# The layer-norm mean folded into the up weights, and another order of loads, in the first phase of a two-phase kernel

## The chip, the cores and the metric

The kernel runs on one core of one Trainium2 chip. The metric is the device time of one execution in microseconds (us); the number given for a kernel is the median of several runs. The engines are named as the profile names them: PE (TensorE, its weight loads apart as PEld), DVE (VectorE), ACT (ScalarE), POOL (GpSimd) and SP (SyncE, which here only issues transfers). They run beside each other and wait for each other on semaphores.

## The reference, cut to what matters

`x` is 8 x 512 x 256 in fp32. It is normalised over its last axis to `xn`. A linear-attention branch makes `s` from `xn`, a two-layer transformer stack makes `f` from `xn`, and the output is `x + s * silu(f)`. The change touches only the stack. One of its two layers:

```python
def _layer(x, wqkv, qs, ksc, wo, lg, lb, w1, b1, w2, b2):
    h = shift_token(x)            # upper half of the channels from one token earlier
    q, k, v = split(h @ wqkv)     # 8 heads of 64
    ...                           # l2norm, rotary, local attention over 128-token windows
    x = x + o @ wo
    h = shift_token(x)
    mu = h.mean(-1, keepdims=True)
    var = h.var(-1, keepdims=True)
    h = (h - mu) / jnp.sqrt(var + 1e-05) * lg + lb
    h = h @ w1 + b1
    a, g = jnp.split(h, 2, axis=-1)
    h = a * jax.nn.gelu(g, approximate=False)
    x = x + h @ w2 + b2
```

## The kernel before, in words

`program` runs two phases one after the other, each with its own block of the five engine programs. `ffn_phase` computes the stack, and writes `xn` (transposed) and `silu(f)` to scratch in DRAM; `delta_phase` reads them and makes the output. The change is in `ffn_phase` alone.

`ffn_phase` has a start and a loop. Each engine has its own program, in the order in which it is written; nothing but semaphores sets the order between engines. All tiles hold channels on the 128 partitions (two chunks, `c` = 0 and 1, of the 256 channels) and the 512 tokens of one batch in the columns. The loop runs over the 8 batches and inside it over the 2 layers, so its body is passed through 16 times.

The start. SP issues the load of the first `x` and then eleven loads of constants and weights, all counted on one semaphore, `loaded` (L184 to L186), in the reverse order of the list: the small ones, then `w2`, `w1`, `wo`, `wqkv`. PE, DVE and ACT wait for all of them (L563, L371, L268). PE then multiplies the raw up weights `w1` by the norm's shift `lb` (88 passes with one column, L575), which gives the bias that goes into `b1`; POOL after that scales `w1` by the norm's gain `lg` (L223). DVE makes the rotary table (L374), adds the bias (L382), and then normalises the first `x` (L388 to L402, with one square root on ACT, L287); PE transposes the result (L583), and ACT copies it to `xT` (L278).

The loop body of one layer on PE: the q, k and v projections (L611, L597), the transposes of q and k (L629), scores, transposes of the probabilities and products with v (L645, L655, L670), the output projection (L694), the mean of the residual over the channels by a matmul with a matrix of 1/256 (L709), the up projection (L727) in six row tiles `m` with two parts each, the variance by the same matrix (L715) between the up tiles `m` = 0 and `m` = 1, and the down projection (L742). On DVE, between them: the residual (L513) into `xT`, the subtraction of the mean (L519) into `xc`, the reciprocal of the deviation (L524), and three operations for each up tile (L544, L545, L532). ACT squares `xc` (L349), takes the square root of the variance (L353), and makes the gelu (L360). The up projection reads `xc`, that is, the residual with its mean taken off, so its first two matmuls wait on `xc_rdy` (L726), one chunk each.

An fp32 matmul stands in the trace as two records, called passes here: the up projection's 352 matmuls are 704 passes.

## Time and profile before

| what | value |
|---|---|
| median of 3 runs | 3958.3 us (3954.27 to 3963.62) |
| the profiled execution, its own time | 3960.21 us |
| span of that execution, first to last instruction | 3958.3 us |
| mean granted TensorE clock | 0.964 |
| start of `ffn_phase`, up to the first pass of the loop | 64.02 us |
| the loop of `ffn_phase`, 16 passes through the body | 64 to 1657 us |
| `delta_phase` | from 1662 us on |
| PE busy, share of the span | 89% |

The profiled execution's own time is 1.9 us over its span, and within the three runs shown. A row of the timeline gives a start, a duration, an engine, a line, what is written from what, and in brackets how long the engine sat idle before it and what ended that. Durations of PE are modelled at their ends: passes that follow each other start closer together than a single one lasts. The share of busy time says little alone, since the start, the loop and the second phase have different limits; the rows below are therefore from single stretches.

### The profile page before, as it was taken

To read this page: it belongs to the slowest core of one execution; us is meant where nothing else is said; L and a number is where in the kernel's file an instruction comes from. 1 tells how busy PE (TensorE), PEld (TensorE's weight loads), DVE (VectorE), ACT (ScalarE), POOL (GpSimd) and SP (SyncE) were. 2 spreads that over 40 slices of the span, in tenths; PEclk is the share of its full clock that TensorE was granted. 3 is DMA by queue.
4 is the path that set the end of the run, shared out by engine and by line. 5 is a ranking of instruction groups with operands and counts; after the bars stand their busy time and mean duration, and the time that the engine had idled before them with its cause. 6 is when DMAs were issued, how large, how long until landed. Compare 5 with 4: busy or idle time off the path is not lost.

```text
span 3958.3 us, 89534 instructions
## 1 busy us (share of the span) xinstructions
PE 3522.2 (89%) x31126; PEld 2213.1 (56%) x31126; DVE 2832.3 (72%) x6346; ACT 2006.0 (51%) x4602; POOL 1713.3 (43%) x1635
## 2 busy tenths in 40 slices
PE   5999999999999999668899889899898898998986
PEld 3444444444444444335666666666666666666665
DVE  3666666666666666467888887888878878878861
ACT  1444444444444444344655665656555656565552
POOL 2323232323222222135555565555656555646441
PEclk9999999999999999878999999999999999999986
DMA  2000000000000000111111111111111112111110
GB/s 115 1 17 0 16 0 16 0 16 0 16 0 16 0 16 0 52 39 29 35 27 31 42 35 34 45 22 43 35 22 49 37 25 45 30 43 33 21 42 6
DMA packets 299001, 104.16 MB, mean 26 GB/s; under 512 B 273265, under 2 KB 286833, under 8 KB 297841
## 3 DMA queue, kind: packets, MB, share of 16 engines
q1 hardware_dynamic: 298624, 99.33, 10.2%
q8 instruction: 214, 3.51, 0.4%
q14 instruction: 163, 1.33, 0.1%
HBM read 73.87 MB, written 25.95 MB: 25 GB/s over the span
## 4 chain that ended last, share of the span: by engine, by line
PE 24%; DVE 13%; ACT 8%; issue 8%; POOL 2%; DMA 2%; SPq 1%; DVEq 0%; POOLq 0%; ACTq 0%
DVE d_acc L1565 4%; PE d_ps L1967 3%; PE d_ps L2085 3%; PE d_ps L2104 3%; PE d_ps L1929 3%; PE d_ps L1893 2%; PE d_ps L2070 2%; DVE d_m L1576 1%; ACT d_on L1389 1%; DVE d_AT L1614 1%; POOL d_qk L1181 1%; PE d_ps L1946 1%; PE d_ps L1938 1%; ACT d_acc L1311 1%; PE d_ps L2080 1%
## 5 line engine op out<-in xcount | busy, mean ns | idle before, releaser
L242 POOL TENSOR_TENSOR f_qk<-f_m 128x512 f32<-128x512 f32 x128 | 162.9, 1273 | 786.1 <-DVE f_m L440 786.1
L1565 DVE SCALAR_TENSOR_TENSOR d_acc<-d_ps,d_cw,d_acc 128x511 f32<-128x511 f32 (+2 forms) x594 | 438.8, 744 | 63.5 <-ACT d_acc L1311 49.5
L1893 PE MATMUL d_ps<-d_xnT,d_wqkv 128*128 128x512 f32 x792 | 407.8, 641 | 10.2 <-DVE d_acc L1565 10.2
L256 POOL TENSOR_TENSOR f_pr<-f_pr,f_rinv 128x512 f32<-128x512 f32 (+1 forms) x256 | 238.2, 933 | 223.1 <-DVE f_rinv L494 223.1
L727 PE MATMUL f_ps<-f_m,f_w 128*128 128x512 f32 (+1 forms) x704 | 308.5, 594 | 14.5 <-DVE f_m L519 14.5
L338 ACT ACTIVATE f_pr<-f_sm,f_nb,f_qsc 128x256 f32<-128x256 f32 (+1 forms) x512 | 288.9, 565 | 63.4 <-DVE f_nb L477 59.7
L1346 ACT ACTIVATE d_m<-d_qk 128x512 f32<-128x512 f32 x130 | 81.6, 628 | 405.4 <-POOL d_qk L1181 405.4
L1186 POOL TENSOR_TENSOR d_rn<-d_ss,d_mhalf 128x8 f32<-128x8 f32 x129 | 222.6, 1726 | 142.4 <-DVE d_ss L1586 141.3
L1227 POOL TENSOR_TENSOR d_on<-d_on,d_gsb 128x1024 f32<-128x1024 f32 x32 | 75.5, 2359 | 443.2 <-ACT d_on L1389 411.8
L727 PEld LDWEIGHTS f_ps<-f_m,f_w 128*128 128x128 f32 (+1 forms) x704 | 131.3, 188 | 188.9 <-issue 185.0
L471 DVE CUSTOM_DVE_ANT_0 f_sm<-f_ps,f_mask 128x256 f32<-128x256 f32 (+1 forms) x512 | 189.2, 406 | 63.4 <-PE f_ps L645 53.3
L611 PE MATMUL f_ps<-f_wqkv,f_xT 128*128 128x512 f32 x512 | 230.5, 599 | 4.3 <-ACT f_xT L278 4.3
L1181 POOL TENSOR_TENSOR d_qk<-d_m 128x512 f32<-128x512 f32 x130 | 164.7, 1267 | 157.3 <-DVE d_m L1576 145.5
L1311 ACT ACTIVATE d_acc<-d_ps,d_cw 128x512 f32<-128x512 f32 x198 | 152.4, 771 | 148.5 <-PE d_ps L1893 147.4
L1929 PE MATMUL d_ps<-d_lm,d_tri 128*128 128x512 f32 x258 | 147.1, 653 | 77.4 <-DVE d_AT L1614 75.9
L1893 PEld LDWEIGHTS d_ps<-d_xnT,d_wqkv 128*128 128x128 f32 x792 | 143.5, 198 | 125.0 <-issue 104.0
L1594 DVE TENSOR_TENSOR d_kbg<-d_qk,d_coef 128x256 f32<-128x256 f32 x256 | 191.9, 788 | 3.0 <-POOL d_qk L1189 1.5
L304 ACT ACTIVATE f_sq<-f_ps 128x512 f32<-128x512 f32 x128 | 75.9, 596 | 229.0 <-DVE f_m L440 217.7
L1602 DVE TENSOR_TENSOR d_em<-d_ex,d_mshift 128x508 f32<-128x508 f32 x128 | 104.3, 815 | 114.1 <-ACT d_ex L1353 114.1
L645 PE MATMUL f_ps<-f_kT,f_qT 64*128 64x256 f32 (+1 forms) x1024 | 157.8, 395 | 26.4 <-DVE f_nb L477 13.9
L1576 DVE TENSOR_TENSOR d_m<-d_ps,d_rope 128x512 f32<-128x512 f32 x260 | 167.0, 684 | 19.7 <-PE d_ps L1908 19.0
L1171 POOL TENSOR_TENSOR d_lm<-d_tri,d_la 128x512 f32<-128x512 f32 x129 | 157.2, 1219 | 44.6 <-DVE d_coef L1555 33.3
(214 smaller groups left out, 8833.2 us busy)
## 6 DMA issues: line engine op xcount, KB each, us to landing
d_wqkv<-in_dwqkv SPq DMA_DIRECT2D x33, 768.0 KB, 4.2
blocks_scratch<-d_LT SPq DMA_DIRECT2D x128, 64.0 KB, 2.0
d_T<-inverse_scratch SPq DMA_DIRECT2D x128, 64.0 KB, 2.2
f_xin<-in_x SPq DMA_DIRECT2D x9, 512.0 KB, 4.4
d_xnT<-xnT_scratch SPq DMA_DIRECT2D x9, 512.0 KB, 4.9
xnT_scratch<-f_xT SPq DMA_DIRECT2D x8, 512.0 KB, 3.5
gate_scratch<-f_gate SPq DMA_DIRECT2D x8, 512.0 KB, 2.6
d_xnG<-xnT_scratch SPq DMA_DIRECT2D x8, 512.0 KB, 3.4
```

Of the source, the lines that this page charges most:

```text
L256: nc.gpsimd.tensor_tensor(pu, pu, rinv[:, w, h:h + 2].rearrange("p (j o) -> p j o", o=1) .to_broadcast([P, 2, 2 * P - k0]), ALU.mult).then ...
L338: nc.scalar.activation(pr[:, u % NPR, j, k0:], sm[:, u % NSM, j, k0:], ACT.Exp, bias=nb[:, u % NSM, j:j + 1], scale=qsc[:, 0, w, h:h + 1], ...
L611: last = mm(ps[:, n % 4, :], shifted(c, w * P, (w + 1) * P), wqkv[:, l, c, part * INNER:(part + 1) * INNER], start=c == 0, stop=c == KC - 1)
L727: last = mm(ps[:P if m < FULL else BOTH, UP_BANK[m % 3] + part, :], w1[:, l, c, up_columns(part, m)], xc[:, c, :], start=c == 0, stop=c == ...
L1181: tt(qk[:, c % 2, :, :].rearrange("p a n -> p (a n)"), m1[:, :], m2[:, :], ALU.add).then_inc(qk_rdy, 1)
L1186: tt(rn[:, :], ss[:, :], mhalf[:, 0:2 * GH], ALU.pow).then_inc(rn_rdy, 1)
L1311: A(acc[:, n % 2, :], ps[:, CV_BANK[n], :], ACT.Identity, bias=cw[:, X, s * CT + t, TAPS:TAPS + 1], scale=cw[:, X, s * CT + t, TAPS - 1:TA ...
L1565: V.scalar_tensor_tensor(out=a[:, k:], in0=ps[:, CV_BANK[n], 0:T - k], scalar=cw[:, X, s * CT + t, TAPS - 1 - k:TAPS - k], in1=a[:, k:], o ...
L1576: V.tensor_tensor(m[:, :].rearrange("p (h a i) -> p h a i", h=2 * GH, a=2), src[:, :, e:e + 1, :].to_broadcast([P, 2 * GH, 2, DH // 2]), r ...
L1594: V.tensor_tensor(hd(kbg[:, k, :]), hd(qk[:, c % 2, 1, :]), heads(coef[:, name, c, s * GH:(s + 1) * GH]), ALU.mult).then_inc(kbg_rdy, 1)
L1893: last = mm(ps[:, CV_BANK[n], :], wqkv[:, X, k, t * P:(t + 1) * P], xnT[:, k, :], start=k == 0, stop=k == KC - 1)
L1929: mm(ps[:, 6, :], tri[:, AFTER, :], lm[:, :, :].rearrange("p h t -> p (h t)"), start=True, stop=True).then_inc(e_ps, 1)
```

## The change

Four things, all in `ffn_phase`.

- The mean's subtraction is linear, so it can be put into the weights: (h - mean(h)) W = h (W - mean over the channels of W), with W the gained weights lg * w1. At the start, DVE scales the matrix of 1/256 by the gain (`lgm`, L405 of the changed file), PE multiplies it with the raw `w1` in six pieces (L604), and DVE writes `w1 * lg - that` back into `w1` (L416). POOL's scaling is gone. In the loop the up projection reads `xT` itself (`shifted(c, 0, T)`) and has no wait for `xc`. DVE still makes `xc`, for the variance.
- The loads: the small ones and `w1` go first, on `loaded`; `wqkv` after them on `wqkv_in`, `wo` and `w2` last on `late_in`. PE waits for `wqkv_in` ahead of the loop and for `late_in` inside it ahead of the output projection.
- DVE normalises the first `x` ahead of its wait for `loaded`, and ACT takes the square root for it ahead of its own.
- `gm_rdy` and `am_rdy` become one semaphore, `um_rdy`, that counts both; `rst_rdy` becomes part of `x1_rdy`.

```diff
-    loads = [(wqkv, io["wqkv"]), (wo, io["wo"]), (w1, io["w1"]), (w2, io["w2"]), (b1, io["b1"]), (vecs, io["vecs"]),
-             (scales, io["scales"]), (trig, io["trig"]), (ident, io["ident"]), (mask, io["mask"]), (mean_w, io["mean_w"])]
+    loads = [(vecs, io["vecs"]), (ident, io["ident"]), (mean_w, io["mean_w"]), (scales, io["scales"]), (trig, io["trig"]),
+             (b1, io["b1"]), (mask, io["mask"]), (w1, io["w1"])]
...
+    UP_PARTS = [(l, t0, min(t0 + T, W1C)) for l in range(LAYERS) for t0 in range(0, W1C, T)]
+    MEAN_BANK = (0, 1, 4, 5, 6, 0)
+    MEANS = 1 + 4 * LAYERS + LAYERS * KC
+    BIASED = MEANS + 2
...
-        for dst, src in loads[::-1]:
+        for dst, src in loads:
             sp.dma_start(flat(dst), src).then_inc(loaded, 16)
+        sp.dma_start(flat(wqkv), io["wqkv"]).then_inc(wqkv_in, 16)
+        sp.dma_start(flat(wo), io["wo"]).then_inc(late_in, 16)
+        sp.dma_start(flat(w2), io["w2"]).then_inc(late_in, 16)
...
-        pool.wait_ge(b1_ps, 1 + 1)
-        for l in range(LAYERS):
-            for c in range(KC):
-                nc.gpsimd.tensor_tensor(w1[:, l, c, :], w1[:, l, c, :], vecs[:, l, 0, c:c + 1].to_broadcast([P, W1C]),
-                                        ALU.mult).then_inc(zw_rdy, 1)
...
+        for l in range(LAYERS):
+            for c in range(KC):
+                nc.vector.tensor_scalar(lgm[:, l, c, :], mean_w[:, :], vecs[:, l, 0, c:c + 1], None,
+                                        ALU.mult).then_inc(rope_rdy, 1)
...
+        for i, (l, t0, t1) in enumerate(UP_PARTS):
+            dve.wait_ge(b1_ps, 1 + 1 + i + 1)
+            for c in range(KC):
+                nc.vector.scalar_tensor_tensor(out=w1[:, l, c, t0:t1], in0=w1[:, l, c, t0:t1], scalar=vecs[:, l, 0, c:c + 1],
+                                               in1=ps[:, MEAN_BANK[i], 0:t1 - t0], op0=ALU.mult,
+                                               op1=ALU.subtract).then_inc(rope_rdy, 1)
...
         transpose_xn(0)
+        pe.wait_ge(rope_rdy, 1 + MEANS)
+        for i, (l, t0, t1) in enumerate(UP_PARTS):
+            if i == 5:
+                pe.wait_ge(rope_rdy, 1 + BIASED + KC)
+            for c in range(KC):
+                last = mm(ps[:, MEAN_BANK[i], 0:t1 - t0], lgm[:, l, c, :], w1[:, l, c, t0:t1], start=c == 0, stop=c == KC - 1)
+            last.then_inc(b1_ps, 1)
+        pe.wait_ge(rope_rdy, 1 + BIASED + len(UP_PARTS) * KC)
+        pe.wait_ge(wqkv_in, 1 + 16)
...
+                pe.wait_ge(late_in, 1 + 32)
                 pe.wait_ge(oT_rdy, 1 + it * NT + NT - 1)
...
-                pe.wait_ge(zw_rdy, WEIGHED)
                 for m in range(HM):
...
-                            if m == 0 and part == 0:
-                                pe.wait_ge(xc_rdy, 1 + it * KC + c + 1)
                             last = mm(ps[:P if m < FULL else BOTH, UP_BANK[m % 3] + part, :], w1[:, l, c, up_columns(part, m)],
-                                      xc[:, c, :], start=c == 0, stop=c == KC - 1)
+                                      shifted(c, 0, T), start=c == 0, stop=c == KC - 1)
```

The order on PE at the start. Before, from the wait for the loads to the first matmul of the loop (`f_w` is here `w1`, `f_vecs` holds `lb`, `f_xnorm` the normalised `x`):

```order
L575 MATMUL f_ps<-f_vecs,f_w 128x1 [waits f_loaded]
...
L575 MATMUL f_ps<-f_vecs,f_w 128x1 x10
L583 MATMUL f_ps<-f_ident,f_xnorm 128x128 [waits f_xn_rdy]
L583 MATMUL f_ps<-f_ident,f_xnorm 128x128 x7
L587 UNCONDITIONAL_BRANCH
L587 BRANCH_PREFETCH_HINT
L587 ISA
L611 MATMUL f_ps<-f_wqkv,f_xT 128x512 [waits f_xT_rdy]
```

After, the same stretch (`f_m` in the pieces of L604 is `lgm`, which lies in that buffer):

```order
L587 MATMUL f_ps<-f_vecs,f_w 128x1 x10
L595 MATMUL f_ps<-f_ident,f_xnorm 128x128 [waits f_xn_rdy]
L595 MATMUL f_ps<-f_ident,f_xnorm 128x128 x7
L604 MATMUL f_ps<-f_w,f_m 128x512 [waits f_rope_rdy]
L604 MATMUL f_ps<-f_w,f_m 128x512 x3
L604 MATMUL f_ps<-f_w,f_m 128x384 x2
L604 MATMUL f_ps<-f_w,f_m 128x512 x4
L604 MATMUL f_ps<-f_w,f_m 128x384 [waits f_rope_rdy]
L604 MATMUL f_ps<-f_w,f_m 128x384
L608 UNCONDITIONAL_BRANCH [waits f_wqkv_in,f_rope_rdy]
L608 BRANCH_PREFETCH_HINT
L632 MATMUL f_ps<-f_wqkv,f_xT 128x512 [waits f_xT_rdy]
```

Twelve matmuls and the wait for DVE's last write into `w1` now stand between the transposes and the loop, and the branch into the loop carries that wait.

The order on PE in the loop body, from the mean to the second up tile. Before (`f_m` in L727 is `xc`, in L715 its square):

```order
L709 MATMUL f_ps<-f_xT,f_mean_w 128x512 [waits f_x1_rdy]
...
L727 MATMUL f_ps<-f_m,f_w 128x512 [waits f_xc_rdy,f_zw_rdy]
L727 MATMUL f_ps<-f_m,f_w 128x512 [waits f_xc_rdy]
L727 MATMUL f_ps<-f_m,f_w 128x512 x2
L715 MATMUL f_ps<-f_m,f_mean_w 128x512 [waits f_xsq_rdy] x2
L727 MATMUL f_ps<-f_m,f_w 128x512 x8
```

After:

```order
L731 MATMUL f_ps<-f_xT,f_mean_w 128x512 [waits f_x1_rdy] x2
L746 MATMUL f_ps<-f_xT,f_w 128x512 x4
L736 REGISTER_ALU
L737 MATMUL f_ps<-f_m,f_mean_w 128x512 [waits f_xsq_rdy]
L736 REGISTER_ALU
L737 MATMUL f_ps<-f_m,f_mean_w 128x512 [waits f_xsq_rdy]
L746 MATMUL f_ps<-f_xT,f_w 128x512 x8
```

The four matmuls of the first up tile stand at the same place, with no wait; the variance behind them keeps its wait.

## Rows read from the trace of the kernel before

**Rows 1.** The page: the span, and busy time by engine.

```profile
span 3958.3 us, 89534 instructions
...
PE 3522.2 (89%) x31126; PEld 2213.1 (56%) x31126; DVE 2832.3 (72%) x6346; ACT 2006.0 (51%) x4602; POOL 1713.3 (43%) x1635
```

**Rows 2.** Busy by stretch: PE, PEld, DVE, ACT, POOL (instructions), PEclk, DMA share, GB/s.

```profile
500.00:1000.00 500.00, 475.99 (x2178) 246.80 (x2176) 327.76 (x939) 227.94 (x545) 151.09 (x148) 1.00 0.02 7
```

**Rows 3.** PE's waits, 64 to 1650 us: line waited for, total us, times, longest.

```profile
PE f_ps L727 <- DVE f_m L519: 14.5, 16, 0.9
```

**Rows 4.** Timeline, layer 0, first batch: start, us, what, count [idle before <-releaser].

```profile
129.97 1.99 PE L709 MATMUL f_ps<-f_xT,f_mean_w 128*128 128x512 f32 x4
...
132.00 1.28 DVE L519 TENSOR_TENSOR f_m<-f_xT,f_ps 128x512 f32<-128x512 f32 x2 [1.26 <-PE f_ps L709]
132.72 1.23 ACT L349 ACTIVATE f_m<-f_m 128x512 f32<-128x512 f32 x2 [7.69 <-DVE f_m L519]
...
132.83 3.67 PE L727 MATMUL f_ps<-f_m,f_w 128*128 128x512 f32 x8 [0.87 <-DVE f_m L519]
...
136.34 1.88 PE L715 MATMUL f_ps<-f_m,f_mean_w 128*128 128x512 f32 x4
...
138.26 0.69 ACT L353 ACTIVATE f_std<-f_ps,f_eps 128x512 f32<-128x512 f32 x1 [4.31 <-PE f_ps L715]
```

**Rows 5.** Timeline of layer 1 of the same batch, the same place.

```profile
228.25 2.02 PE L709 MATMUL f_ps<-f_xT,f_mean_w 128*128 128x512 f32 x4
...
231.21 3.67 PE L727 MATMUL f_ps<-f_m,f_w 128*128 128x512 f32 x8 [0.94 <-DVE f_m L519]
...
234.06 0.20 ACT L287 ACTIVATE f_rstd<-f_mv 128x4 f32<-128x4 f32 x1 [1.73 <-DVE f_mv L394]
...
236.63 0.69 ACT L353 ACTIVATE f_std<-f_ps,f_eps 128x512 f32<-128x512 f32 x1 [2.37 <-PE f_ps L715]
```

**Rows 6.** Transfers issued in 0 to 70 us: count, KB, us to landing.

```profile
f_wqkv<-in_wqkv SPq DMA_DIRECT2D x1, 3072.0 KB, 23.6
f_w<-in_w SPq DMA_DIRECT2D x1, 2816.0 KB, 14.8
f_w<-in_w SPq DMA_DIRECT2D x1, 1536.0 KB, 8.5
```

**Rows 7.** Timeline of the start of the kernel.

```profile
7.80 0.91 SPq L186 DMA_DIRECT2D f_w<-in_w  x2
...
32.83 18.67 PE L575 MATMUL f_ps<-f_vecs,f_w 128*128 128x1 f32 x88 [32.83 <-DMA f_wqkv<-in_wqkv]
51.58 10.10 POOL L223 TENSOR_TENSOR f_w<-f_w,f_vecs 128x1408 f32<-128x1408 f32 x4 [50.74 <-PE f_ps L575]
...
55.99 6.16 DVE L402 TENSOR_SCALAR f_xnorm<-f_xin,f_mv,f_rstd 128x256 f32<-128x256 f32 x4
...
62.21 1.97 PE L583 MATMUL f_ps<-f_ident,f_xnorm 128*128 128x128 f32 x8 [10.71 <-DVE f_xnorm L402]
```

**Rows 8.** Timeline of PE: the first 24 passes of the qkv projection, layers 0 and 1.

```profile
64.02 12.17 PE L611 MATMUL f_ps<-f_wqkv,f_xT 128*128 128x512 f32 x24
...
163.81 10.72 PE L611 MATMUL f_ps<-f_wqkv,f_xT 128*128 128x512 f32 x24
```

**Rows 9.** Single lines: count, duration ns min/median/max, first and last start.

```profile
L709 PE MATMUL f_ps<-f_xT,f_mean_w x64: 590/592/697, 130.0 to 1619.4; 128*128 128x512 f32 x64
...
L727 PE MATMUL f_ps<-f_m,f_w x704: 592/592/668, 132.8 to 1641.2; 128*128 128x512 f32 x160, 128*106 128x512 f32 x16
...
L575 PEld LDWEIGHTS f_ps<-f_vecs,f_w x88: 288/333/338, 32.8 to 51.1; 128*128 128x128 f32 x80, 128*106 128x106 f32 x8
...
L556 DVE SCALAR_TENSOR_TENSOR f_xT<-f_ps,f_vecs,f_xT x16: 750/752/752, 158.9 to 1553.7; 128x512 f32<-128x512 f32 x16
```

**Rows 10.** PE's sequencer at the loop heads: count, ns min/median/max, first and last start.

```profile
L587 PEldq COMPARE_BRANCH  x8: 87/223/262, 255.5 to 1645.2; - x8
...
L2197 PEldq COMPARE_BRANCH  x7: 88/1930/2298, 2234.9 to 3831.5; - x7
```

More of the change, by code:

```diff
@@ L102, in ffn_phase @@
     xc, xsq = m1, m2
+    lgm = m2[:, :, :].rearrange("p l (c n) -> p l c n", n=P)
     std = sb("std", [P, T])
@@ L112, in ffn_phase @@
     loaded = sem("loaded")
+    wqkv_in = sem("wqkv_in")
+    late_in = sem("late_in")
     x_in = sem("x_in")
@@ L153, in ffn_phase @@
     std_rdy = sem("std_rdy")
-    rst_rdy = sem("rst_rdy")
-    gm_rdy = sem("gm_rdy")
-    am_rdy = sem("am_rdy")
+    um_rdy = sem("um_rdy")
     up_ps = sem("up_ps")
@@ L267, in _ @@
     def _(act):
-        act.wait_ge(loaded, 1 + LOADED)
         act.wait_ge(rope_rdy, 1 + 1)
@@ L289, in _ @@
         first_std(0)
+        act.wait_ge(loaded, 1 + LOADED)
         copy_xn(0)
@@ L370, in _ @@
         nc.vector.memset(eps_t[:, :], LN_EPS).then_inc(rope_rdy, 1)
-        dve.wait_ge(loaded, 1 + LOADED)
-        for l in range(LAYERS):
-            for k in range(4):
-                nc.vector.tensor_tensor(rope[:, l, :, k, :], trig[:, :, k, :],
-                                        scales[:, l, k:k + 1, :].to_broadcast([P, NT, DH]),
-                                        ALU.mult).then_inc(rope_rdy, 1)
-        dve.wait_ge(rope_rdy, 1 + 4 * LAYERS + 1)
-        dve.wait_ge(b1_ps, 1 + 1)
-        bt = ps[:, 7, 0:2 * LAYERS * HM].rearrange("p (l k m) -> p l k m", l=LAYERS, k=2)
-        for rows, ks, ms in ((slice(0, P), slice(0, 2), slice(0, FULL)), (slice(0, BOTH), slice(0, 1), slice(FULL, HM))):
-            nc.vector.tensor_tensor(b1[rows, :, ks, ms], b1[rows, :, ks, ms], bt[rows, :, ks, ms], ALU.add).then_inc(rope_rdy, 1)
         def first_norm(b):
@@ L406, in _ @@
         first_norm_end(0)
+        dve.wait_ge(loaded, 1 + LOADED)
+        for l in range(LAYERS):
+            for k in range(4):
+                nc.vector.tensor_tensor(rope[:, l, :, k, :], trig[:, :, k, :],
+                                        scales[:, l, k:k + 1, :].to_broadcast([P, NT, DH]),
+                                        ALU.mult).then_inc(rope_rdy, 1)
+        dve.wait_ge(rope_rdy, 1 + 4 * LAYERS + 1)
+        for l in range(LAYERS):
+            for c in range(KC):
+                nc.vector.tensor_scalar(lgm[:, l, c, :], mean_w[:, :], vecs[:, l, 0, c:c + 1], None,
+                                        ALU.mult).then_inc(rope_rdy, 1)
+        dve.wait_ge(b1_ps, 1 + 1)
+        bt = ps[:, 7, 0:2 * LAYERS * HM].rearrange("p (l k m) -> p l k m", l=LAYERS, k=2)
+        for rows, ks, ms in ((slice(0, P), slice(0, 2), slice(0, FULL)), (slice(0, BOTH), slice(0, 1), slice(FULL, HM))):
+            nc.vector.tensor_tensor(b1[rows, :, ks, ms], b1[rows, :, ks, ms], bt[rows, :, ks, ms], ALU.add).then_inc(rope_rdy, 1)
+        for i, (l, t0, t1) in enumerate(UP_PARTS):
[4 more added lines that the diff above has]
+                                               op1=ALU.subtract).then_inc(rope_rdy, 1)
         with nc.Fori(0, B, engines=[dve.engine], hint_back_edge=True) as b:
@@ L523, in _ @@
                 dve.wait_ge(std_rdy, 1 + it + 1)
-                nc.vector.reciprocal(rst[:, :], std[:, :]).then_inc(rst_rdy, 1)
-                dve.wait_ge(rst_rdy, 1 + it + 1)
+                nc.vector.reciprocal(rst[:, :], std[:, :]).then_inc(x1_rdy, 1)
+                dve.wait_ge(x1_rdy, 1 + it * (KC + 1) + KC + 1)
                 def gated(m):
@@ L592, in project_v @@
                     if w == 0:
[L593 removed]
+                        pe.wait_ge(rope_rdy, 1 + BIASED)
                     if w >= 2:
@@ L734, in _ @@
                     transpose_xn(b + 1)
-                pe.wait_ge(am_rdy, 1 + it * HM + 4)
+                pe.wait_ge(um_rdy, 1 + 2 * (it * HM + 4))
                 for c in range(KC):
```

20 lines of the change are left out of this document (9 added, 11 removed).

## The prediction

> **What bounds the kernel now.** I read the page first: PE is the busiest engine, 89% of the span [rows 1]. That share is a mean over two phases, so the next view is the busy time by stretch. In a stretch of 500 us in the middle of the loop that the change touches, PE works 476 us, at a granted clock of 1.00, and DVE 328 us [rows 2]. PE sets the pace of this loop: what shortens the loop is a gap of PE that closes, or PE work that goes. The change takes no PE work out of the loop, so only gaps count. The view of PE's waits names the gap at issue: line 727, the up projection, waits 16 times for DVE's line 519, the subtraction of the mean, 14.5 us in all [rows 3]. The timelines of both layers show it in place [rows 4, 5]: the mean's four passes end, DVE subtracts twice, and PE stands idle 0.87 or 0.94 us until the first chunk is there. The other place is the start, where one engine waits for another in single file: the loads land at 32.8 us, PE makes the bias for 18.7 us, DVE normalises `x` after that, PE transposes at 62.2 us [rows 7], and the loop's first pass starts at 64.02 us [rows 8]. The second phase isn't touched.
>
> **The gap in the loop.** First the true distance between passes. Layer 1's first 24 passes of the projection take 10.72 us [rows 8], with the last one shown at its full 0.592 us [rows 9]: (10.72 - 0.59) / 23 = 0.44, and in the undisturbed eight passes of the first up tile and the variance behind it, 136.34 - 132.83 = 3.51 for eight [rows 4]; I take 0.43 from start to start. A pass that ends at 131.96 (129.97 + 1.99) started at about 131.37, so the next one could start at 131.80; it starts at 132.83. That is 1.03 us in layer 0, and 231.21 against 228.25 + 2.02 - 0.16 = 230.11, so 1.10 us, in layer 1 [rows 4, 5]. The second wait of line 726, for the other chunk, adds 3.67 - (7 x 0.43 + 0.59) = 0.07 us. Sixteen passes through the body: 8 x (1.10 + 1.17) = 18.2 us. This is more than the 14.5 us of the waits, since those count from the modelled end.
>
> Does something else come late once the gap is closed? The variance comes next on PE and needs both squares. They end at 132.72 + 1.23 = 133.95, and nothing ahead of them moves: DVE still subtracts when the mean is there. The first up tile would run from 131.80 to 135.25, so the squares are 1.3 us early. In layer 1 they are about as early, and ACT's extra square root there ends at 234.26, ahead of the variance, which ends near 235.5 instead of 236.6 [rows 5]. So the variance, the deviation, DVE's reciprocal and everything behind them move forward by the same 1.1 us; no later wait changes its slack. Reading `xT` one column off instead of `xc` costs nothing by the mean's own passes, which read the same tile in the same way at 592 ns, the up projection's median [rows 9]. The wait on `late_in` is one constant that was reached long before, on a matmul that already waits for two others; the merged semaphores only change numbers. I cost them at nothing: PE's queue hides them, and without that cover some 0.1 us times 16, an estimate.
>
> **The start.** What goes: the wait from 19 to 32.8 us for weights that the bias doesn't need; DVE's normalisation behind the bias, from 51.6 to 62.2 us, in which the four operations of line 402 take 6.16 us beside POOL's 10.1 us of scaling [rows 7]; and POOL's scaling itself, which no one waits for (the first up tile comes at 132.8 us). What comes: the twelve matmuls and DVE's twelve operations on `w1`. Step by step:
>
> Landing. The queue's transfers land in the order of issue: `w2` is issued at 7.80 and lands 8.5 us later, at 16.3; `w1`, issued at about 8.3, lands after 14.8 us at 23.1 [rows 6, 7]. So 2816 KB took 6.8 us, 414 KB per us. Up to and with `w2` 3090 KB had been asked for; in the new order, up to and with `w1`, it is 4370 KB. That lands at 16.3 + 1280 / 414 = 19.4 us. Bounds: 18 us, and 32.8 us if all transfers shared the bandwidth to the end.
>
> Bias and transposes: unchanged work, 18.67 us, then 64.02 - 62.21 = 1.81 us up to the next matmul [rows 7, 8]. With a step of 0.1 us that is 40.0 us. `x` was loaded first in both orders, so it is normalised while the weights still come in; DVE's table and the four small scalings lie beside the bias.
>
> Means. Eight matmuls with 512 columns are 16 passes, 6.9 us; four with 384 columns are 8 passes of three quarters, 2.6 us. Together 9.45 us at the full rate. But PE isn't at its full rate then: in layer 0 the first 24 passes took 12.17 us where layer 1 took 10.72 [rows 8], and through the whole bias stage a weight load took 333 ns [rows 9]. I read that as the lower of the two clock levels, 1.2 GHz, until a few us into dense passes; the bias stage ahead of it doesn't lift it. These 1.45 us are lost on the first dense work, which is now the means. So 10.9 us, and PE is through at 51.0.
>
> DVE's part. One operation on 512 columns with one operand in PSUM takes 0.752 us [rows 9]; two per piece are 1.50 us, less than the 1.72 us that PE needs for the piece, so DVE keeps up, and only the last two, with 384 columns, stand behind PE: 2 x 0.56 = 1.1 us. The loop starts at 52.1 us plus a step and the entry, 0.4 us: 52.5 us, at the full rate if the 1.5 us of idleness don't cost it. Against 64.02 + 1.45 = 65.47 us that is 13.0 us.
>
> What the entry costs is the one price with no row. Before, the branch into the loop was taken while the transposes ran; now it carries the wait for DVE, so what follows it is on the path. PE's branch back at the head of this same loop takes 87 to 262 ns, the one at the head of the second phase's longer loop up to 2298 ns [rows 10]; those are the bounds, and I take 0.3 us with the nearer loop. The Trainium skill, "Runtime: NRT & Kernel Launch", section on instruction fetch mechanics, speaks for the dearer end: a taken branch whose target isn't in the two pages that are held has to wait for a fetch of the target. By that rule the start would give 11.0 us instead of 13.0, and the sum 29.2; rows 10 show both kinds and not which of them an entry is.
>
> **Sum.** 18.2 + 13.0 = 31.2 us. The profiled execution would go from 3960.2 to 3929.0 us. It lies 1.9 us above the median of the runs shown, 3958.3 us; against that median the forecast is 3927.1, and I say 3927 us. A difference of 0.2%, 8 us, is about what a measurement of this kernel can tell from no change.
>
> **The rivals.** *The loads share the bandwidth*, or the new work at the start eats the earlier landing: if `w1` landed at 32.8 us with the rest, bias, means and DVE's end would put the loop at 66 us, as good as now. The landing times of `w1` and `w2` against `wqkv` [rows 6] speak against it, but the order there was another one. Then only the loop gains: 3940 us. *The gap moves on*: PE would then wait for the squares at the variance, or DVE's chain behind the deviation would hold the up tiles' buffers, and only the start gains: 3945 us. It needs the squares more than 1.3 us late; nothing in the rows delays them. *Slower*: the 704 up passes read a tile that is one column off and that DVE reads at the same time. If a pass took as long as the longest of line 727, 668 ns instead of 592 [rows 9], that would be 704 x 0.076 = 53 us, so 22 us slower, 3980 us. From 44 ns a pass on it eats the gain of 31 us. The mean's 64 passes, which read the same and have a median of 592 ns, speak against it; their longest, 697 ns, is a single one that stands at a wait. *It doesn't do what it says*: both gains vanish, since PE stays behind DVE at both places, 3958 us; the order of instructions, in which the waits are gone from PE, speaks against it.
>
> **How the numbers follow.** The forecast gets 0.80, the loads that share 0.08, the gap that moves on 0.06, no effect 0.03, slower passes 0.03. Faster by over 0.2%: 0.94; within: 0.03; slower: 0.03. The forecast's own bounds: landing at 18 us and no price for the entry give 1.7 us more; an entry of 2.3 us and a clock that falls again in the idle 1.5 us (1.45 us) cost 3.5 us; the loop's gaps, counted as 14.5 us, cost 3.7 us; the runs of before scatter by 4 to 5 us. That is 3920 to 3937 us. To leave out no more than 2 in 10 it takes in the loads that share, up to 3941 us, and no more.
>
> **What would show it.** In the profile after, the wait of the up projection for DVE's subtraction is gone from PE's waits, and the first up tile starts 0.43 us behind the mean's last pass. Body for body PE's work is the same, and one batch (two layers) is 2.3 us shorter. The bias stage starts at 19 to 20 us, the means take about 11 us, and the first pass of the loop starts at 52 to 54 us at its full rate. The second phase has the length it had. I am wrong if `w1` lands later than 25 us, if PE gets a new wait at the variance, or if the up passes' median is not 592 ns.

## The result, and the profile after

The kernel after takes 3969.6 us (median of 15 runs), the kernel before 3954.7 us in the same runs: a ratio over all the runs of 1.0041, 95% interval 1.0030 to 1.0051. So it is slower by 0.4%, where I had said 3927 us and faster. In short: the first phase gained much of what was said, and the second phase, which the diff leaves alone, lost more. The profiled execution of the kernel after took 3972.87 us, its span is 3971.0 us, against 3960.21 and 3958.3 us before. The page of the kernel after, for [rows 1]: the span, the busy time by engine, and the queue that fetches PE's instructions (packets, MB, share of 16 engines' time).

```profile
span 3971.0 us, 89633 instructions
...
PE 3561.9 (90%) x31150; PEld 2244.5 (57%) x31150; DVE 2832.2 (71%) x6362; ACT 2009.1 (51%) x4602; POOL 1695.2 (43%) x1631
...
q8 instruction: 214, 3.51, 0.4%
```

**The first phase went by the working.** The timeline of the start after, for [rows 7] (L587 is the bias, L595 the transposes, L604 the means, L416 DVE's writes into `w1`):

```profile
19.49 18.67 PE L587 MATMUL f_ps<-f_vecs,f_w 128*128 128x1 f32 x88 [19.49 <-DMA f_w<-in_w]
...
38.02 1.95 PE L595 MATMUL f_ps<-f_ident,f_xnorm 128*128 128x128 f32 x8
...
39.76 10.13 PE L604 MATMUL f_ps<-f_w,f_m 128*128 128x512 f32 x24
...
48.63 2.45 DVE L416 SCALAR_TENSOR_TENSOR f_w<-f_w,f_vecs,f_ps 128x512 f32<-128x512 f32 x4 [0.31 <-PE f_ps L604]
```

The bias starts at 19.49 us (19.4 was said), the means take 10.13 us (10.9), DVE's last write ends at 48.63 + 2.45 = 51.08 us. The loop's first 24 passes, for [rows 8], from the timeline of PE alone:

```profile
51.44 10.56 PE L632 MATMUL f_ps<-f_wqkv,f_xT 128*128 128x512 f32 x24 [1.55 <-DVE f_w L416]
```

They start at 51.44 us (52.5 was said) and take 10.56 us, not the 12.17 of before: the slow beginning was paid at the means, whose first pass takes 1061 ns and the third 593. And the landings, for [rows 6], last column us from issue to landing:

```profile
f_wqkv<-in_wqkv SPq DMA_DIRECT2D x1, 3072.0 KB, 18.5
f_w<-in_w SPq DMA_DIRECT2D x1, 2816.0 KB, 11.6
```

`w1` lands at some 7.8 + 11.6 = 19.4 us. In the loop, the timeline of layer 0 of the first batch, for [rows 4]:

```profile
116.06 1.99 PE L731 MATMUL f_ps<-f_xT,f_mean_w 128*128 128x512 f32 x4
...
117.88 3.60 PE L746 MATMUL f_ps<-f_xT,f_w 128*128 128x512 f32 x8
...
118.80 1.23 ACT L350 ACTIVATE f_m<-f_m 128x512 f32<-128x512 f32 x2 [7.69 <-DVE f_m L531]
...
121.32 1.88 PE L737 MATMUL f_ps<-f_m,f_mean_w 128*128 128x512 f32 x4
```

The mean's last pass ends at 118.05, so it starts at 117.46; the up projection follows at 117.88, 0.42 us behind, where it was 1.46 us before. The variance (L737) waits for nothing. The up passes are what they were, 592 ns in the median and 595 at most, from the view of the single line, for [rows 9]:

```profile
L746 PE MATMUL f_ps<-f_xT,f_w x704: 590/592/595, 117.9 to 1613.5; 128*128 128x512 f32 x160, 128*106 128x512 f32 x16
```

Among PE's waits from 52 to 1625 us, the one for the subtraction [rows 3] is gone:

```profile
PE f_ps L691 <- DVE f_pT L499: 19.1, 80, 0.3
PE f_ps L666 <- DVE f_nb L489: 13.9, 16, 0.9
```

The first row is one that I had not counted: 80 waits, 19.1 us, for DVE's copy of the transposed probabilities; before, the view of 64 to 1650 us has 64 waits, 15.9 us:

```profile
PE f_ps L670 <- DVE f_pT L487: 15.9, 64, 0.3
```

The second phase begins 27.4 us earlier, as the first instruction of its timelines shows (before, then after):

```profile
1662.13 0.10 POOL L1157 MEMSET d_em<- 128x4 f32 x1 [54.58 <-POOLq L2241]
```

```profile
1634.76 0.10 POOL L1176 MEMSET d_em<- 128x4 f32 x1 [53.75 <-POOLq L2260]
```

**The second phase, which the diff doesn't touch, got longer.** From its first instruction to the end of the span it takes 3958.3 - 1662.1 = 2296.2 us before and 3971.0 - 1634.8 = 2336.2 us after: 40 us. PE's sequencer at the head of its loop of batches shows at what rate (line, instruction, count, ns min/median/max, first and last start). Before, then after:

```profile
L2197 PEldq BRANCH_PREFETCH_HINT  x7: 36/40/40, 1968.0 to 3567.1; - x7
```

```profile
L2216 PEldq BRANCH_PREFETCH_HINT  x7: 36/36/36, 1942.7 to 3576.8; - x7
```

The seven starts are six batches apart: (3567.1 - 1968.0) / 6 = 266.5 us a batch before, 272.3 us after. Most of the 40 us are lost here, batch by batch. Two things differ in the same stretch of 500 us. The busy time by stretch, with PEclk behind the engines, of before and after:

```profile
3000.00:3500.00 500.00, 451.96 (x5732) 319.01 (x5731) 412.29 (x780) 298.70 (x673) 280.55 (x264) 0.97 0.16 35
```

```profile
3000.00:3500.00 500.00, 450.68 (x5572) 319.12 (x5573) 396.00 (x757) 290.02 (x659) 270.53 (x258) 0.94 0.15 32
```

PE's granted clock is 0.97 before and 0.94 after. And the groups of PE's instructions in 2000 to 3500 us (count, busy us, mean ns, idle us ahead and what ended it): L1893 is L1912 after, the projections of the second phase; L1993 is L2012, 128 passes on 32 x 32 tiles in one burst, once in each of the four turns that a batch is worked through in (8 batches, so 32 bursts).

```profile
L1893 PE MATMUL d_ps<-d_xnT,d_wqkv 128*128 128x512 f32 x552 | 280.4, 632 | 0.0
...
L1993 PE MATMUL d_ps<-d_Y,d_R 32*32 32x32 f32 x2944 | 30.9, 193 | 21.0 <-DVE d_Y L1687 21.0
```

```profile
L1912 PE MATMUL d_ps<-d_xnT,d_wqkv 128*128 128x512 f32 x528 | 278.9, 654 | 0.0
...
L2012 PE MATMUL d_ps<-d_Y,d_R 32*32 32x32 f32 x2816 | 30.4, 194 | 39.1 <-issue 19.8 <-DVE d_Y L1706 19.3
```

The projections' passes take 654 ns, not 632, and ahead of the burst's passes stand 19.8 us of idle time put down to "issue": PE waits for nothing that the profile shows. One such burst, in PE's timelines. Before:

```profile
2543.14 1.30 PE L1993 MATMUL d_ps<-d_Y,d_R 32*32 32x32 f32 x128 [1.63 <-DVE d_Y L1687]
2544.37 1.98 PE L1893 MATMUL d_ps<-d_xnT,d_wqkv 128*128 128x512 f32 x4
```

After, at the same place of the same batch:

```profile
2523.98 1.21 PE L2012 MATMUL d_ps<-d_Y,d_R 32*32 32x32 f32 x120 [1.63 <-DVE d_Y L1706]
2527.72 0.33 PE L2012 MATMUL d_ps<-d_Y,d_R 32*32 32x32 f32 x8 [2.53 <-issue]
2527.99 3.78 PE L1912 MATMUL d_ps<-d_xnT,d_wqkv 128*128 128x512 f32 x4
```

Before, the 128 passes run through in 1.30 us. After, PE stops behind pass 120 for 2.5 us, and the four projection passes that follow take 3.78 us and not 1.98. The view of the transfers of 2524 to 2528 us shows what happens in the stop (the row of GB/s has 40 slices of 0.1 us):

```profile
GB/s 0 0 0 0 0 0 0 0 0 0 164 0 0 0 0 0 0 0 0 0 0 0 0 0 0 0 0 82 0 0 0 0 0 0 0 0 0 0 0 0
...
q8 instruction: 1, 0.02, 1.9%
```

At 2525.0 us, 0.2 us ahead of the stop, one packet of the instruction queue begins to be fetched. It takes 1.2 us (1.9% of 16 engines' 4 us), and PE goes on at 2527.72; what fills the 1.5 us between, these rows don't show. By the page, that queue moved 214 packets and 3.51 MB, 16.4 KB each. That it is PE's follows from the counts: 207 of them lie in the second phase, which at 256 instructions each is 53.0 thousand, and PE runs 50.4 thousand instructions there, the next engine 6.4 thousand. The Trainium skill, "Runtime: NRT & Kernel Launch", section on instruction fetch mechanics, says that instructions come in 16 KiB blocks of 256, the next one fetched while the current one runs, and that crossing a block's end is mostly hidden. The size agrees with 16.4 KB. That the crossing is hidden holds for 22 of this trace's 32 bursts, and not for the ten that stop.

And the clock, in PEclk of three stretches after: ahead of the burst, behind it, and further on; then the stretch behind the burst before:

```profile
2510.00:2523.90 13.90, 12.35 (x179) 7.85 (x178) 11.57 (x18) 8.45 (x18) 3.84 (x3) 1.00 0.23 29
2525.70:2532.50 6.80, 4.78 (x42) 2.17 (x43) 4.63 (x10) 3.51 (x13) 3.04 (x3) 0.50 0.01 4
2534.00:2546.00 12.00, 12.00 (x150) 8.62 (x149) 11.24 (x18) 9.38 (x16) 4.53 (x5) 1.00 0.38 78
```

```profile
2544.40:2552.40 8.00, 7.38 (x152) 5.22 (x148) 7.62 (x16) 7.53 (x21) 3.98 (x4) 1.00 0.13 33
```

After the stop PE runs 6.8 us at 0.50, the 1.2 GHz level. In the whole trace of the kernel after ten of the 32 bursts stop, always behind pass 120 or pass 115, and in all ten the granted clock falls to 0.50 within 1.7 to 3.7 us of the burst's start. Before, none of the 32 stops, and the nearest fall is 6.3 us behind a burst's start.

**What the diff does to the second phase.** The first phase's program on PE got 49 instructions longer, DVE's 18, ACT's 1, and POOL's 4 shorter, by the lengths of the compiled programs. The traces bear out PE's and ACT's (49 and 1 instructions more executed) and can't show the other two, since those engines' loops changed as well. So every instruction of the second phase lies at another place in the packets. A pass is two instructions (the page counts as many weight loads as matmuls), and the burst's 128 passes are 256: each burst crosses the end of one packet, and the 49 decide behind which pass.

### The profile page after: what moved, and what is told of

Its sections match the earlier page's. It is cut to its first block, busy times and chain, and to the rows that moved or that the text cites. A ratio compares the mean times of both kernels' runs of the same rounds, so it can differ in the third digit from the quotient of the medians.

```text
span 3971.0 us, 89633 instructions
## 1 busy us (share of the span) xinstructions
PE 3561.9 (90%) x31150; PEld 2244.5 (57%) x31150; DVE 2832.2 (71%) x6362; ACT 2009.1 (51%) x4602; POOL 1695.2 (43%) x1631
## 3 DMA queue, kind: packets, MB, share of 16 engines
q8 instruction: 214, 3.51, 0.4%
## 4 chain that ended last, share of the span: by engine, by line
PE 28%; DVE 12%; ACT 8%; issue 7%; POOL 2%; DMA 1%; SPq 1%; DVEq 0%; ACTq 0%; POOLq 0%
DVE d_acc L1584 4%; PE d_ps L1912 3%; PE d_ps L1986 3%; PE d_ps L2104 3%; PE d_ps L2123 3%; PE d_ps L1948 3%; PE d_ps L2089 3%; DVE d_m L1595 1%; ACT d_on L1408 1%; DVE d_AT L1633 1%; PE d_ps L1957 1%; PE d_ps L1965 1%; POOL d_qk L1200 1%; ACT d_acc L1330 1%; PE d_ps L2099 1%
## 5 line engine op out<-in xcount | busy, mean ns | idle before, releaser
L1912 PE MATMUL d_ps<-d_xnT,d_wqkv 128*128 128x512 f32 x792 | 419.6, 657 | 10.3 <-DVE d_acc L1584 10.3
L746 PE MATMUL f_ps<-f_xT,f_w 128*128 128x512 f32 (+1 forms) x704 | 307.6, 592 | 0.0
L746 PEld LDWEIGHTS f_ps<-f_xT,f_w 128*128 128x128 f32 (+1 forms) x704 | 132.1, 188 | 170.1 <-issue 166.2
L1912 PEld LDWEIGHTS d_ps<-d_xnT,d_wqkv 128*128 128x128 f32 x792 | 147.5, 203 | 129.7 <-issue 108.4
```

Source lines behind the costliest of these rows:

```text
L746: last = mm(ps[:P if m < FULL else BOTH, UP_BANK[m % 3] + part, :], w1[:, l, c, up_columns(part, m)], shifted(c, 0, T), start=c == 0, stop ...
L1912: last = mm(ps[:, CV_BANK[n], :], wqkv[:, X, k, t * P:(t + 1) * P], xnT[:, k, :], start=k == 0, stop=k == KC - 1)
```

## The experiments

The theories. *Placement*: the second phase is slower because its instructions lie elsewhere in the fetched packets. *Moment*: it is slower because it starts earlier, and meets something in time. Of placement there are two forms, PE's program or the other engines'. Instructions are moved by adding semaphore increments, one instruction each, to a semaphore that no later instruction waits for. The results; the length of the second phase is from its first instruction to the end of the span, "low" is the time that PE's clock stood at 0.50 in stretches that begin in it, up to 130 us ahead of its end (the stretch of 38 to 58 us in which it starts isn't counted), "stops" the gaps of over 0.5 us between PE's passes of one line in the loop of the second phase, with their sum. The last four columns are read from one profiled execution each, whose time lay between 2 us below and 7 us above its kernel's median, the one of before 5.5 us above; so their lengths are good to some 6 us:

| run | median us | ratio to before, 95% interval | second phase us | a batch us | low us | stops |
|---|---|---|---|---|---|---|
| before | 3954 to 3956 | 1 | 2296.2 | 266.5 | 150 | 0 |
| after | 3969.6 | 1.0041 (1.0030 to 1.0051) | 2336.2 | 272.3 | 242 | 12, 26.5 us |
| e1, before + 49 on PE | 3983.8 | 1.0077 (1.0060 to 1.0093) | 2318.7 | 270.7 | 205 | 16, 32.1 us |
| e2, after + 207 on PE | 3946.7 | 0.9978 (0.9968 to 0.9987) | 2312.5 | 267.5 | 174 | 0 |
| e3, before + 256 on PE | 3970.9 | 1.0048 (1.0031 to 1.0065) | 2305.1 | 266.9 | 150 | 0 |
| e4, before + the others' | 3963.7 | 1.0022 (1.0012 to 1.0032) | 2302.8 | 267.4 | 164 | 0 |
| e5, after + 30 on PE | 3965.3 | 1.0022 (1.0010 to 1.0034) | 2334.3 | 272.3 | 236 | 12, 23.6 us |
| e6, after + 207, hidden | 3934.6 | 0.9947 (0.9934 to 0.9959) | 2302.5 | 267.8 | 164 | 0 |
| e7, loop's part alone | 3936.6 | 0.9953 (0.9940 to 0.9966) | 2293.3 | 266.7 | 143 | 0 |
| e8, before + 30 on PE | 3960.9 | 1.0019 (1.0011 to 1.0028) | 2294.8 | 266.5 | 157 | 14, 24.4 us |
| e9, e6 + the others' | 3926.4 | 0.9930 (0.9916 to 0.9943) | 2290.3 | 266.6 | 143 | 0 |
| e10, before, all as after | 3992.7 | 1.0092 (1.0077 to 1.0107) | 2327.3 | 271.8 | 229 | 12, 26.3 us |
| e11, start's part alone | 3950.5 | 0.9988 (0.9979 to 0.9997) | 2300.2 | 267.8 | 164 | 0 |
| e12, e9, DVE's loop moved | 3927.3 | 0.9933 (0.9919 to 0.9947) | 2294.2 | 266.7 | 143 | 0 |

The first four runs had one form, with 49, 207 or 256 increments at the head of the second phase's program on PE, ahead of its wait for the loads:

```diff
+        for _ in range(49):
+            pe.sem_inc(passed, 1)
         pe.wait_ge(loaded, 1 + LOADED)
         gates(0)
```

**e1, the kernel before with PE's program as long as after.**

> The kernel before with 49 semaphore increments put into PE's program at the head of the second phase, where PE waits some 30 us for its loads. The change had lengthened PE's program by 49 instructions ahead of the second phase's loop; nothing else of the change is in here. If the second phase is slower because its instructions stand 49 places further on in PE's program (theory 1, placement), this kernel loses what the second phase lost in the profile of the change, 2336 - 2296 = 40 us: about 3955 + 40 = 3995 us, and the matmuls of line 1993 stall some 2.5 us in two of four turns. If it is slower because it starts 27 us earlier, at another moment against the clock's steps (theory 2, moment), or for another engine's program (theory 3), this kernel takes 3955 us as before.

3983.8 us: 49 increments that compute nothing, and that PE passes while it waits, make the kernel before 29 us slower. That is short of the 3995 us that placement on PE alone should have given; e10 below goes on from here. The stops are there, in the same two of the loop's four turns, and at the same passes, 120 seven times and 115 six times. Moment falls as a cause that is needed: here the second phase begins at 1662.0 us, as before.

**e2, the kernel after, moved on to a whole packet.**

> The changed kernel with 207 semaphore increments put into PE's program at the same place: 49 + 207 = 256 instructions, which is the 16384 bytes of one instruction packet in the trace. Theory 1, placement: the second phase stands in its packets as it stood before, so it has its old length of 2296 us, and the first phase's gain of 27.5 us shows: 3955 - 27.5 = 3927 us. Theories 2 and 3: 3970 us, as the changed kernel without them.

49 + 207 = 256, so the second phase lies in its packets as before. The stops are gone, a batch takes 267.5 us. The head of its loop of batches:

```profile
L2218 PEldq BRANCH_PREFETCH_HINT  x7: 36/36/40, 1950.7 to 3555.7; - x7
```

But 3946.7 us isn't 3927. The increments cost 0.15 us each by their rows, 32 us, where PE's wait is 22 us; PE's first product of the second phase starts at 1667.78 us, 10.8 us later than in the kernel after (1656.98):

```profile
1667.78 3.60 PE L1867 MATMUL d_ps<-d_wgate,d_xnT 128*128 128x32 f32 x16 [41.39 <-issue]
```

That is about half of the 20 us that are missing; e6 and e9 go after both halves.

**e3, the control.**

> Control: the kernel before with 256 increments at that place, one whole packet. Theory 1, placement modulo a packet: 3955 us, no change. If it is the mere number of added instructions, or the increments cost time themselves, it is slower: over 3965 us.

A whole packet on the kernel before changes nothing in the loop (266.9 us a batch, no stop), but 256 increments take 39.5 us, and PE's first product comes at 1702.0 and not at 1686.3 us. The 16 us more are these, so as a time the control missed; as a rate of the loop it held.

**e4, the other engines alone.** 18 increments on DVE, 1 on ACT, and 125 on POOL, by which its trace has 124 instructions more (4 less, in packets of 128, half of PE's: the second instruction queue moves 8.2 KB a packet).

> The kernel before with the shifts that the change gave the other engines: 18 increments on DVE, 1 on ACT, 124 on POOL (4 fewer instructions, modulo the 128 of their 8192-byte packets), at the head of the second phase; PE's program is untouched. Theory 3, the other engines' programs: about 3995 us. Theories 1 and 2: 3955 us.

9 us slower, without a stop on PE: the others' places count for something, but not for the 40 us. The column of batches says the same: the four runs with PE in its old place and the other engines not (e2, e4, e6, e11) take 267.4 to 267.8 us a batch, those with all in their old places (before, e3, e7, e9, e12) 266.5 to 266.9.

**e5 and e8, the same 30 increments on either kernel.** From the two kinds of bursts I had worked out how far into a packet one may begin.

> The kernel after, with 30 semaphore increments at the head of the second phase's program on PE. Two runs before this one each carried such increments, at 0.15 us apiece; here they cost 4.5 us in a wait of 22 us, so nothing. Theory 1 (placement): in the kernel after, the burst of 128 short passes (line 1993 of the kernel before) stops for 2.2 to 2.8 us at its pass 120 or 115, where a packet of 256 instructions ends; in two of the four turns of a batch the burst begins 16 and 26 instructions into a packet. With 30 more it begins at 46 and 56, beyond the 43 that ran without a stop in the kernel before: no stop, a batch of 265 to 269 us, and 3927 to 3940 us. Theory 2 (the earlier start moves the second phase against something in time): the length stays, 3970 us.

> The kernel before, with the same 30 increments on PE that are tried on the kernel after. Theory 1 (placement): two turns' bursts now begin 253 and 7 instructions into a packet instead of 223 and 233, so at least the second fills a whole packet in about 1.3 us and should stop near its pass 124; 3962 to 3990 us. Theory 2 (moment, or the increments themselves): the increments are hidden and nothing moves, 3955 us.

The time that I expected of e5 was wrong, 3965 us (its runs lie between 3952 and 3975, the profiled one at 3972) and not 3927 to 3940: my zone of safe places was. But where the stops went is placement to the instruction. 30 instructions are 15 passes, and the stops moved from passes 120 and 115 to 105 and 100, here the one at 105, in the rows of PE's timeline:

```profile
2524.93 1.08 PE L2012 MATMUL d_ps<-d_Y,d_R 32*32 32x32 f32 x105 [1.63 <-DVE d_Y L1706]
2528.82 0.54 PE L2012 MATMUL d_ps<-d_Y,d_R 32*32 32x32 f32 x23 [2.82 <-issue]
```

In e8 the end of the packet should come behind pass 115 + 19 / 2 = 124.5 in one turn and past the burst's end in the other. It came behind pass 125 in the one turn; in the other no burst of the loop stops, and PE stops behind the first pass of the projections that follow it, seven times. The one turn:

```profile
2596.01 1.24 PE L1993 MATMUL d_ps<-d_Y,d_R 32*32 32x32 f32 x125 [1.61 <-DVE d_Y L1687]
2599.37 0.31 PE L1993 MATMUL d_ps<-d_Y,d_R 32*32 32x32 f32 x3 [2.11 <-issue]
```

e8 also shows what stops alone are worth. It has 14 of them (4 in the burst, 7 in the projections, 3 in the passes behind the burst) with 24.4 us, about as many as the kernel after, but its clock stood low for 157 us in all and not for 242, and its second phase isn't longer, 2294.8 us. A stop in the projections isn't followed by the low clock as one in the burst is. One of the seven, in PE's timeline, then PEclk of the stretch behind it and of the one behind the stopped burst above:

```profile
2006.29 0.70 PE L1893 MATMUL d_ps<-d_xnT,d_wqkv 128*128 128x512 f32 x1
2008.92 1.45 PE L1893 MATMUL d_ps<-d_xnT,d_wqkv 128*128 128x512 f32 x3 [1.94 <-issue]
```

```profile
2008.50:2016.00 7.50, 7.08 (x149) 5.33 (x149) 7.26 (x11) 6.22 (x14) 5.48 (x5) 1.00 0.18 52
2599.40:2606.00 6.60, 6.60 (x73) 3.85 (x74) 5.22 (x8) 2.62 (x8) 4.53 (x5) 0.50 0.01 2
```

Behind six of the seven the clock stays at 1.00 for over 34 us; the seventh lies in a low stretch that had begun ahead of it. Down the table, the second phase's length goes with the low clock, and not with the stops: against before, after has 92 us more of it and is 40 us longer, e5 85 and 38, e10 79 and 31, e1 55 and 22.5, each time 0.40 to 0.45 us for 1 us at half the rate. So the low clock is enough for the 40 us; how much of these the stops add of themselves can't be read from the runs. That the 30 increments made e8 some 7 us slower by its medians fits placement, but it is short of the 3962 us that I had expected at least.

**e6 and e9, the kernel after with its places restored and the price hidden.** e6 has 70 increments ahead of the first phase's wait for the loads and 137 ahead of the second's; e9 besides 110 on DVE, 127 on ACT and 5 on POOL (4 instructions more in its trace) at the head of the second phase:

```diff
+        for _ in range(70):
+            pe.sem_inc(passed, 1)
         pe.wait_ge(loaded, 1 + LOADED)
         mm = nc.tensor.matmul
...
+        for _ in range(137):
+            pe.sem_inc(passed, 1)
         pe.wait_ge(loaded, 1 + LOADED)
         gates(0)
```

> The kernel after, with 207 increments on PE as in an earlier run, but 70 of them ahead of the first phase's wait for its loads (10.5 us in a wait of about 12) and 137 ahead of the second phase's (20.6 us in a wait of 22). So the second phase's instructions on PE lie in the packets as in the kernel before, and the 10.8 us that the increments cost in the earlier run are hidden. Theory 1 (placement): the prediction's own sum comes out but for the small shifts of the other engines' programs, 3927 to 3940 us. Theory 2 (moment): 3970 us, or the 3947 us of the earlier run if what it gained wasn't placement alone.

> The kernel after with its 207 hidden increments on PE, and besides 110 on DVE, 127 on ACT and 4 on POOL at their heads of the second phase (16.5 us in DVE's wait of 26, 19 us in ACT's of 17), so that every engine's second phase lies in its packets as in the kernel before. The run with PE's alone gave 3934.6 us, 7.5 over the prediction. Theory 1 (placement, of the other engines too, whose shift alone made the kernel before 9 us slower): 3926 to 3931 us, the prediction's sum. Theory 2 (the prediction's sum was too large by 7 us): no change, 3933 to 3937 us.

3934.6 and 3926.4 us, both as placement has it (the two intervals just overlap; the batches, 267.8 and 266.6 us, go the same way). 3926.4 beats both kernels, by 0.7% the one before and by 43 us the one after, with increments alone. The same groups of e9 as of the kernel after above (L1920 and L2020 are its L1912 and L2012), then the head of its loop of batches and its second phase's first instruction:

```profile
L1920 PE MATMUL d_ps<-d_xnT,d_wqkv 128*128 128x512 f32 x533 | 270.0, 630 | 0.0
...
L2020 PE MATMUL d_ps<-d_Y,d_R 32*32 32x32 f32 x2816 | 29.8, 193 | 19.4 <-DVE d_Y L1714 19.4
```

```profile
L2226 PEldq BRANCH_PREFETCH_HINT  x7: 36/40/40, 1935.0 to 3534.4; - x7
```

```profile
1634.17 0.10 POOL L1178 MEMSET d_em<- 128x4 f32 x1 [53.34 <-POOLq L2270]
```

No idle time is put down to issue ahead of the burst, the projections' mean is 630 ns, a batch is (3534.4 - 1935.0) / 6 = 266.6 us.

**e10, the opposite: the kernel before with all four engines' places as after.** e1 and e4 together.

> The kernel before with PE's 49 increments, DVE's 18, ACT's 1 and 124 on POOL (which is 4 less in packets of 128): all second-phase programs lie in the packets as in the kernel after, and the first phase is as before. Theory 1 (placement): the whole loss of the kernel after, +40 us in the second phase, without its gain: 3985 to 3997 us. Theory 2: PE's 49 alone gave 3984; if the others don't add, 3980 to 3985 us.

37 us slower than before, with an unchanged first phase, and 9 us slower than e1: within what placement had said. By the profiles its second phase is 31 us longer, where that of the kernel after was 40; whether the other 9 us are more than these single profiles differ by isn't settled. Its burst stops like that of the kernel after, from PE's timeline:

```profile
2003.42 1.21 PE L1998 MATMUL d_ps<-d_Y,d_R 32*32 32x32 f32 x120 [1.63 <-DVE d_Y L1692]
2007.14 0.33 PE L1998 MATMUL d_ps<-d_Y,d_R 32*32 32x32 f32 x8 [2.51 <-issue]
```

**e7 and e11, the change's two parts alone.** e7 takes the wait and the tile in the loop only, and leaves the mean in the weights:

```diff
-                            if m == 0 and part == 0:
-                                pe.wait_ge(xc_rdy, 1 + it * KC + c + 1)
...
-                                      xc[:, c, :], start=c == 0, stop=c == KC - 1)
+                                      shifted(c, 0, T), start=c == 0, stop=c == KC - 1)
```

> The kernel before with one part of the change: the up projection reads the residual itself and doesn't wait for the subtraction; the start is as before, and the weights don't have the mean taken off, so this part of the computation is left out. PE's program is 2 instructions shorter, those of the other engines are as long as before. Theory 1 (placement): the loop's 18 us are gained and the second phase keeps its length: 3936 us, 3934 to 3941. Theory 2 (moment: any shift of the second phase in time costs it some 30 to 40 us): 3965 to 3980 us.

e11 is the kernel after with these lines put back, and 205 increments on PE as in e6:

> The kernel after without the loop's part: the up projection again reads the residual less its mean and waits for the subtraction (with the mean taken off the weights too, the result is the same). 205 hidden increments put PE's second phase where it was, 2 instructions short as in the run of the loop alone. By the traces the start gains 12.6 us (64.02 to 51.44). Theory 1: 3954 - 12.6 + up to 9 for the other engines' places: 3941 to 3951 us. Theory 2 (the start's gain is lost again later): 3954 us or more.

Both came out, e11 at the upper end of its range. e7 gains 17.5 us (18.2 were said for the loop) with a second phase that starts 18.5 us earlier and isn't longer; in e9 it starts 28.0 us earlier, where the kernel after has 27.4, and isn't longer either. So the moment doesn't explain the loss. e7's up projection (L725) follows the mean's start by 1.82 us where the kernel before needs 2.86:

```profile
129.68 1.99 PE L709 MATMUL f_ps<-f_xT,f_mean_w 128*128 128x512 f32 x4
131.50 3.60 PE L725 MATMUL f_ps<-f_xT,f_w 128*128 128x512 f32 x8
```

e11's loop starts at 52.47 us, a batch of its first phase takes 198.97 us (198.53 before), its second phase begins 10.0 us earlier, and 4 us of that go into a longer second phase, as in e6 (6 us), where the other engines aren't put back either.

**e12, a rest in the first phase.** The timelines of DVE show a pause of 0.27 us for nothing ahead of the copy in L499 of the kernel after, in both layers; the view of PE's waits has 16 more for it. e12 moves 10 of DVE's 110 increments ahead of the first phase's wait for its loads.

```profile
482.43 0.17 DVE L506 RECIPROCAL f_rinv<-f_rsum 128x2 f32<-128x2 f32 x1
482.87 0.42 DVE L499 COPY f_pT<-f_ps 128x256 f32<-128x256 f32 x1 [0.27 <-issue]
```

> The kernel of the last run with every engine's increments, but 10 of DVE's 110 stand ahead of the first phase's wait for its loads (1.5 us in a wait of 6); the second phase lies as it did. In the kernel after, a batch of the first phase is 1.7 us shorter, not 2.3: in all 16 passes through the body PE waits 0.2 us more for DVE's copy of the transposed probabilities (line 487 before, 499 after), ahead of which DVE stands 0.27 us for nothing that the profile shows, beside a fetch of instructions. Theory 1 (placement of DVE's own first phase): with 10 instructions more the packet ends behind such a copy; the 80 waits of 19.1 us become 64 of 16, a batch takes 196.3 us, 3921 to 3924 us. Theory 2 (the merged semaphores delay DVE): the 80 waits stay, a batch takes 196.8 us, 3926 us.

```profile
PE f_ps L695 <- DVE f_pT L501: 16.9, 64, 0.5
```

The 80 waits (19.3 us in e9) became 64 (16.9 us; before 64 with 15.9), and a batch of the first phase takes 196.6 us, not 196.9: most of the pause was DVE's placement. The total didn't move, 3927.3 us, where 3921 to 3924 was expected: the loop began 1.3 us later, at 52.30, and the second phase was 4 us longer, within what runs differ by. So the waits are explained, and no time was won.

## Why the prediction was wrong, point by point

- *Landing at 19.4 us, the bias behind it, 10.9 us of means, loop at 52.5 us*: right (19.49, 10.13, 51.44); the slow beginning cost the means some 0.5 us, in the first two passes, not 1.45. The rival of loads that share the bandwidth is out.
- *The entry into the loop at 0.3 us*, taken with the nearer loop of [rows 10]: DVE's last write ends at 51.08, the first pass starts at 51.44, so 0.36 us. The rule of the Trainium skill that I set against it (the same page and section, a taken branch waits for a fetch), which I had priced at 2.3 us, doesn't show at this entry.
- *The start's 13.0 us*: 64.02 - 51.44 = 12.6 us, and 12.17 - 10.56 = 1.6 us less in the loop's first passes: 14.2 us.
- *The loop's 18.2 us*: 18.5 us in e7, where the first phase is otherwise as before, but 27.4 - 14.2 = 13.2 us in the kernel after. The mechanism was right; 3.2 us of the difference are the 16 waits more for DVE's copy, which e12 traces mostly to the place of DVE's instructions. The remaining 1.8 us against the 18.2 aren't settled.
- *Slower passes, the gap that moves on, no effect*: 592 ns as before, no wait at the variance, the wait gone; all three out. One reading behind them was wrong and changed nothing: the mean's longest pass, 697 ns, isn't a single one, it is the first of the four in each of the 16 passes through the body.
- **"The second phase isn't touched", and "has the length it had"**: this is the step that failed. It was put at nothing, without work that hides it and without bounds, because its text is the same. It grew by 40.0 us, 27.4 were gained, and the span is 12.7 us longer. What the runs showed in its place: PE's program is 49 instructions longer ahead of it, ten of its 32 bursts stop at the end of a packet, and the clock is low for 92 us more. e1 and e10 make it longer without the change, e9 makes the change come out at 3926.4 us without the loss. I had listed the matmuls that were new on PE and didn't ask where they put the code behind them.
- What I had as a rival on the slower side was another mechanism; nothing in my cases had the second phase in it, so the chance of slower, 0.03, was too small by far, and the range of 3920 to 3941 us held only for a kernel whose second phase keeps its place in the packets. That e9's 3926.4 us meets the 3927 so closely is in part luck: 27.4 to 28.0 us were gained ahead of the second phase and not 31.2, and the kernel before took 3955.7 us in those runs, not the 3958.3 that I had subtracted from.

What stays open: why the fetch is late in some turns and not in others. In the ten stopped bursts of the kernel after the fetch begins 0.95 to 1.7 us behind the burst's first pass; in the five bursts of the same two turns that didn't stop it began 3.6 to 4.3 us ahead of it. In the loop's other two turns no burst stops in any of the traces, whatever the place. Also open is why PE stands still for more than 2 us where the fetch takes 1.2. What makes the difference wasn't tried, and my guess on it (how far into a packet a burst may begin) failed in e5.

## What to carry to other kernels

An edit that adds or removes instructions ahead of a loop moves the loop in its fetched packets, on every engine: count them by engine and give the untouched part behind them a term of its own, with both signs. Where time appears in code that wasn't touched, look for idle time put down to issue inside a burst of short instructions, see whether the granted clock falls behind it, and move the code by instructions that do nothing before any other explanation is believed; move it by more than one amount, since 30 moved the stops here and removed little of the loss (e5). And when a tuned kernel is compared with a changed one, compare them at the same place modulo a packet: here the same change reads as 0.4% slower or 0.7% faster.

## What the runs showed of the hardware that I had not expected

- A stop of 2.2 to 2.8 us of PE at the end of a packet of 256 instructions within a burst of short passes, and the granted clock at the 1.2 GHz level 1.7 to 3.7 us behind the burst's start in all ten cases of the kernel after: the pause of 2.5 us shown above had 6.8 us at half rate behind it.
- The stop moves with the program to the pass: 120 and 115, with 30 instructions more 105 and 100, with 30 on the kernel before 125.
- A stop of like length in the projections isn't followed by the low clock: in e8 PEclk is 1.00 behind a stop of 1.94 us there and 0.50 behind one of 2.11 us in the burst.
- A semaphore increment takes 0.15 us on PE, so 207 of them outlast a wait of 22 us.
- The branch back at the head of the second phase's loop, up to 2298 ns before [rows 10], takes 362 to 377 ns in the kernel after wherever it is taken: one of the dear places of before became cheap, and the batch was longer all the same.
